# A gated delta rule on one core: wide key and query products, seeded output banks, and work moved between engines

### Which function is being tuned?

```python
value_corrected = attn @ v_beta                      # attn = inverse of the unit triangular matrix
k_cumdecay = attn @ (k_beta * g_exp[..., None])
# for each chunk c:
v_prime = v_c - kcd_c @ state
inter   = (q_c @ state) * ge_c[..., None]
out     = inter + intra @ v_prime                    # intra = masked (q k^T) * decay
state   = state * gel_c[..., None] + (k_c * kd_c).T @ v_prime
```

### What does the change do?

In `delta_heads`:
- **Key and query products.** The keys are held with a copy of the queries on each side (`KQ` has four parts: q, k, k, q). One full 128-column product per head multiplies keys and queries at once by that head's state, into `R[h]`: the key rows land on the head's own partitions, the query rows on the other half. `QS`, the loads of `GE` and the four gate-row stores behind them go. Each product signals by itself (`kss`), and `UU` is formed in two instructions of 64 partitions.
- **Seeded output banks.** ScalarE scales the query rows by the gate (`GEX`, a new kind in `GALL`) and writes them to `OI`; the intra-chunk product then adds to them with `start=False`. Two full products at the start of the stage (`first`) write the banks once, and VectorE clears the columns of chunk 0 (`blank`). The two heads are swapped between the partition halves in `OI`, `SZ` and the output weights.
- **Signals.** Each state product signals by itself (`st`), so the update of head 0 waits for head 0's product alone.
- **Inverse and norm.** The inverse steps move from VectorE to GpSimd; `YN` moves from ScalarE (four instructions) to GpSimd (one).
- **Fill.** TensorE's units take other slots, and in slot n `back` comes before `turn_output` and `project_output` of the visit before.

In `delta_gates` one transpose group, one copy and four stores go and four copies to `GALL` come. In `delta_front` `TO` lies in another buffer.

```diff
@@ delta_gates
-            sp.wait_ge(rows, 2)
-            for tt in range(TB):
-                sp.dma_start(by_head(gerows, tt), rowse[HV * tt:HV * tt + HV, :, :]).then_inc(st, 16)
...
-            pe.wait_ge(acts, 5)
-            for q in range(TB):
-                mm = nc.tensor.transpose(ebank[:, q * P:(q + 1) * P], flat(ge)[:, q * P:(q + 1) * P], C.ident[:, :])
...
-            act.wait_ge(turned, 2)
-            nc.scalar.copy(rowse[:, :, :], ebank[:, :].rearrange("p (q n) -> p q n", q=TB)).then_inc(rows, 1)
             act.wait_ge(cleared, GROUPS)
             for c2, h in pairs:
                 nc.scalar.copy(place(GALL, KDEC0 + h, c2, h), of(kd, c2, h)).then_inc(placed, 1)
+                nc.scalar.copy(place(GALL, GEX, c2, 1 - h), of(ge, c2, h)).then_inc(placed, 1)
@@ delta_heads, sync
-                sp.dma_start(KQ[i % 3][:, :, :, :].rearrange("p c k n -> p (c k n)"), kq_d[i]).then_inc(kql[i % 3], 16)
-                for h in range(GROUPS):
-                    sp.dma_start(GE[i % 2][:, h, :], head_rows(gerows, g, h, P)[:, b * SEQ:(b + 1) * SEQ]
-                                 ).then_inc(gel[i % 2], 16)
+                src = kq_d[i].rearrange("p (c k n) -> p c k n", c=NCH, k=3)
+                sp.dma_start(KQ[i % 3][:, :, 1:4, :], src).then_inc(kql[i % 3], 16)
+                sp.dma_start(KQ[i % 3][:, :, 0, :], src[:, :, 2, :]).then_inc(kql[i % 3], 16)
...
-                    sp.wait_ge(qs, 2 * i)
@@ delta_heads, tensor
+        VALUE_SLOTS = {1: (0, 1), 2: (2,), 3: (3, 4), 4: (5,), 5: (6,), 7: (7,)}
+        GATE_SLOTS = {8: (0,), 9: (1,), 13: (2, 3), 15: (4,), 16: (5,), 17: (6,), 20: (7,)}
...
+            for x in OI:
+                nc.tensor.matmul(x[:, :], C.ident[:, :], XT[:, 0, 0:SEQ], start=True, stop=True).then_inc(first, 1)
...
-                        for h in range(GROUPS):
-                            pe.wait_ge(su, 14 * i + 2 * (c - 1) + h + 1)
-                            mm = nc.tensor.matmul(R[0][hrows(h), 0:HD], kq[:, c, 0, :], S[:, h, :], start=True, stop=True)
-                        mm.then_inc(kss, 1)
-                        for h in range(GROUPS):
-                            nc.tensor.matmul(inter[hrows(h), :], QS[i % 2][:, c, h, :], S[:, h, :], start=True, stop=False,
-                                             skip_group_check=True)
+                if sub == 0 and c > 0:
+                    for h in range(GROUPS):
+                        pe.wait_ge(su, 14 * i + 2 * (c - 1) + h + 1)
+                        nc.tensor.matmul(R[h][:, 0:HD], kq[:, c, 2 - 2 * h:4 - 2 * h, :].rearrange("p k n -> p (k n)"), S[:, h, :],
+                                         start=True, stop=True).then_inc(kss, 1)
...
-                        pe.wait_ge(uu, 7 * i + c)
+                        pe.wait_ge(seeded, 14 * i + 2 * (c - 1) + 1)
+                        pe.wait_ge(uu, 14 * i + 2 * c)
                         src = UU[:, :]
-                    nc.tensor.matmul(R[1][:, 0:HD], UBD[i % 2][:, c, :], src, start=True, stop=True).then_inc(vp, 1)
+                    nc.tensor.matmul(R[0][:, 2 * HD:3 * HD], UBD[i % 2][:, c, :], src, start=True, stop=True).then_inc(vp, 1)
...
-                            mm = nc.tensor.matmul(R[h][:, HD:2 * HD], KD[i % 2][:, c, h, :], VP[c % 2][:, :],
-                                                  start=True, stop=True)
-                        mm.then_inc(st, 1)
+                            nc.tensor.matmul(R[h][:, HD:2 * HD], KD[i % 2][:, c, h, :], VP[c % 2][:, :],
+                                             start=True, stop=True).then_inc(st, 1)
...
-                    mm = nc.tensor.matmul(inter, ITB[i % 2][:, c, :], VP[c % 2][:, :], start=(c == 0), stop=True,
-                                          skip_group_check=True)
+                    mm = nc.tensor.matmul(OI[c // 4][:, at:at + HD], ITB[i % 2][:, c, :], VP[c % 2][:, :], start=False,
+                                          stop=True, skip_group_check=True)
@@ delta_heads, scalar
+                if sub == 0 and c > 0:
+                    if c == 4 and i > 0:
+                        act.wait_ge(yo, 2 * i)
+                    for h in range(GROUPS):
+                        other = hrows(1 - h)
+                        act.wait_ge(kss, 14 * i + 2 * (c - 1) + h + 1)
+                        nc.scalar.activation(OI[c // 4][other, (c % 4) * HD:(c % 4 + 1) * HD], R[h][other, 0:HD], ACT.Copy,
+                                             scale=GALL[other, i // BATCH, i % BATCH, GEX, c:c + 1]).then_inc(seeded, 1)
...
-                    for c in (2 * step - 4, 2 * step - 3):
-                        nc.scalar.activation(YN[:, c, :], YO[q % 2][:, c, :], ACT.Copy, scale=RM[:, c:c + 1]).then_inc(yn, 1)
@@ delta_heads, gpsimd
-                    nc.gpsimd.tensor_tensor(QS[i % 2][:, :, h, :], KQ[i % 3][:, :, 2, :],
-                                            GE[i % 2][:, h, :].rearrange("p (c n) -> p c n", c=NCH), ALU.mult).then_inc(qs, 1)
...
                 nc.gpsimd.tensor_tensor(RM[:, :], MS[:, :], mhalf[:, :], ALU.pow).then_inc(rms, 1)
+                pool.wait_ge(rms, q + 1)
+                if q > 0:
+                    pool.wait_ge(ot, q)
+                nc.gpsimd.tensor_tensor(YN[:, :, :], YO[q % 2][:, :, :], RM[:, :].unsqueeze(2).broadcast_to([P, 4, HD]), ALU.mult
+                                        ).then_inc(yn, 1)
...
+                        k = SLOTS * b + n - 4
+                        if 0 <= k < STEPS and g + 1 < HK:
+                            if k == 0 and g > 0:
+                                pool.wait_ge(ust, 32 * g)
+                            inverse(g + 1, k)
@@ delta_heads, vector
-                    dve.wait_ge(kss, 7 * i + c)
-                    stt(UU[:, :], R[0][:, 0:HD], gate(i, NGE, c), VB[i % 2][:, c, :], ALU.mult, ALU.add).then_inc(uu, 1)
+                    for h in range(GROUPS):
+                        own = hrows(h)
+                        dve.wait_ge(kss, 14 * i + 2 * (c - 1) + h + 1)
+                        stt(UU[own, :], R[h][own, 0:HD], GALL[own, i // BATCH, i % BATCH, NGE, c:c + 1], VB[i % 2][own, c, :],
+                            ALU.mult, ALU.add).then_inc(uu, 1)
...
+                    if q % 2 == 0 and q // 2 + 1 < VISITS:
+                        dve.wait_ge(yo, q + 1)
+                        nc.vector.memset(OI[0][:, 0:HD], 0.0).then_inc(blank, 1)
```

188 lines of the change are left out of this document (77 added, 111 removed).

### Where does the old version spend its time?

How to read it: one execution, slowest core, us unless ns; L and a number is a source line. 1 busy time by engine, 2 the same in 40 slices (tenths; PEclk the granted TensorE clock), 3 DMA queues, 4 the chain that set the end, 5 groups by cost and what they waited for, 6 DMA issues and landing times. The chain is left out here.

```text
span 4140.9 us, 72912 instructions
## 1 busy us (share of the span) xinstructions
PE 3745.5 (90%) x25090; PEld 2705.5 (65%) x25090; DVE 2563.6 (62%) x6909; ACT 2186.4 (53%) x5769; POOL 944.4 (23%) x849
## 2 busy tenths in 40 slices
PE   7989988888985989979999999999999999968777
PEld 4555555555653555568888888888888888845444
DVE  4752478887335899856666666666666666432632
ACT  3741267777114776745666666666666666522222
POOL 0010000000001444443233232332323323221211
PEclk9999999999996999989999999999999999979879
DMA  2010100000004766643333333333333333122012
...
DMA packets 443148, 322.81 MB, mean 78 GB/s; under 512 B 330208, under 2 KB 380064, under 8 KB 440736
## 3 DMA queue, kind: packets, MB, share of 16 engines
q1 hardware_dynamic: 439712, 309.75, 26.1%
...
## 5 line engine op out<-in xcount | busy, mean ns | idle before, releaser
L2481 ACT ACTIVATE d_heads_VP<-d_heads_chain,d_GALL 128x128 f32<-128x128 f32 x512 | 188.7, 368 | 632.8 <-PE d_heads_chain L2375 629.6
L2624 DVE SCALAR_TENSOR_TENSOR d_heads_S<-d_heads_S,d_GALL,d_heads_chain 128x128 f32<-128x128 f32 x768 | 232.6, 344 | 381.3 <-PE d_heads_chain L2382 379.3
L2560 POOL TENSOR_TENSOR d_heads_KD<-d_heads_KR,d_GALL 128x512 f32<-128x512 f32 x256 | 269.9, 1075 | 284.1 <-ACT d_heads_KR L2449 284.1
L637 ACT ACTIVATE b_heads_PR<-b_heads_sc,b_heads_NM 128x128 f32<-128x128 f32 (+3 forms) x512 | 269.3, 534 | 114.2 <-DVE b_heads_NM L701 114.0
L2261 PE MATMUL d_heads_value<-all_XT,d_heads_WVZ 128*128 128x256 f32 x1024 | 294.1, 391 | 17.8 <-POOL d_heads_ZS L2539 17.8
L2406 PE MATMUL d_heads_projected<-d_heads_WO,d_heads_OT 128*128 128x256 f32 x1024 | 288.0, 394 | 20.1 <-ACT d_heads_OT L2500 20.0
L2602 DVE SCALAR_TENSOR_TENSOR d_heads_CY<-d_heads_value,d_CW,d_heads_CY 128x511 f32<-128x511 f32 (+2 forms) x384 | 283.2, 742 | 21.4 <-ACT d_heads_CY L2442 21.3
L2047 DVE SCALAR_TENSOR_TENSOR d_front_CY<-d_front_proj,d_CW,d_front_CY 128x511 f32<-128x511 f32 (+2 forms) x384 | 269.6, 744 | 31.2 <-ACT d_front_CY L1948 26.1
L2283 PE MATMUL d_heads_value<-d_heads_WVZ,all_XT 128*128 128x256 f32 x1024 | 284.6, 380 | 0.2 <-DVE d_heads_CY L2602 0.2
L2382 PEld LDWEIGHTS d_heads_chain<-d_heads_VP,d_heads_KD 128*128 128x128 f32 x1792 | 263.4, 191 | 30.3 <-ACT d_heads_VP L2481 9.2
L2382 PE MATMUL d_heads_chain<-d_heads_VP,d_heads_KD 128*128 128x128 f32 x1792 | 277.2, 277 | 5.7 <-ACT d_heads_VP L2481 5.7
...
## 6 DMA issues: line engine op xcount, KB each, us to landing
...
d_heads_GE<-d_gerows SPq DMA_DIRECT2D x128, 256.0 KB, 5.3
...
d_heads_ITB<-d_it SPq DMA_DIRECT2D x128, 128.0 KB, 2.9
...
```

The lines of the kernel that those rows point to most:

```text
L637: nc.scalar.activation(PR[p % 3][j][:, at:at + w], SC[p % 2][j][:, at:at + w], ACT.Exp, bias=NM[:, u % 2, t, slot:slot + 1], scale=-1.0 if ...
L2560: nc.gpsimd.tensor_tensor(KD[i % 2][:, 4 * q:4 * q + 4, h, :], KR[q][:, :, :], decay, ALU.mult).then_inc(kds, 1)
L2624: stt(S[:, h, :], S[:, h, :], gate(i, GEL0 + h, c), R[h][:, HD:2 * HD], ALU.mult, ALU.add).then_inc(su, 1)
```

### How long did it take before?

| | us |
|---|---|
| three runs | 4143.36, 4137.34, 4141.33 (median 4141.33) |
| the profiled execution | 4142.65 |
| its span, first to last instruction | 4140.9 |
| TensorE busy over the span | 3745.5 (90%) |
| VectorE, ScalarE, GpSimd busy | 2563.6, 2186.4, 944.4 |

### What was expected?

Bound: the ring (3.23 us a chunk) and TensorE's own order (3.54), close together. Visits of 26.74 plus reserves, 27.15 for 28.64: 4142.65 - 63 x 1.49 + 1.9 - 7 x 0.18 = 4049, as median 4048 us; range 3980 to 4125.

### What happened to the run time?

New time over old: 0.9834, so faster.

The changed kernel takes 4074.50 us (median of 4 runs, 4062.19 to 4075.08) where the kernel before took 4142.34 beside it (4 runs, 4137.34 to 4149.72): ratio 0.9834, 95% interval 0.9819 to 0.9848. The profiled execution is 4074.39 us with a span of 4072.6. The forecast was 4048; the gain is 68 us and not 93.

The account below looks back on a forecast made before the run.

Parts of the forecast that it names:

- the ring: Per-chunk dependency loop: `S` update, key products, `UU`, `UBD` product, `VP` copy, state products; 3.23 us a turn before the change.
- step 7-0: From `VP` of chunk 7 to `VP` of the next visit's chunk 0, which needs no state: 2.18 us.
- the lateness of chunk 5: ScalarE's squares delay the seeds to 2.05 us; two SiLU copies then precede `VP`; state products start at 3.92.
- Rival (a): ScalarE costs less: seeds at 0.25 us, squares fitting their gaps, no reserve; 26.1 us a visit, 3982 us; chance 0.15.
- rival (b): ScalarE becomes the bound: seeds stand ahead of SiLU copies, these ahead of `VP`; 1 us a visit, 4111 us; chance 0.17.
- Rival (c): The inverse on GpSimd makes it slower: decides from 0.96 us a step, 4237 us at 1.1; chance 0.08.
- Rival (d): Nothing moves: wide key products release `UU` later and the seeds eat the rest; 4138 us; chance 0.04.
- Each at the whole one's 0.35, overlapping as the two `S` updates do: Price of the two half-height `UU` instructions on VectorE: done at 2.13 us into the chunk, before TensorE's fill ends at 2.40.
- a plain chunk: A chunk with one fill unit in the last gap, where `VP` decides: 3.34 us, forecast for chunks 1, 2, 3 and 6.
- The reserves: Added to each visit: 0.15 us for late `RM` and `YN` on GpSimd, 0.25 for half the reckoning's remaining shortfall before.
- Bare ring 3.05 for 3.23: In the last visit, without fill, a turn falls from 3.23 to 3.05 us, saving 7 x 0.18.
- Half of the 1.0 I put to the inverse: The same reckoning gave the old visit 27.6 us for 28.64 measured; half the 1.0 was laid to VectorE's inverse steps.

Follow-up runs that it names:

- experiments 7: The changed kernel with the two SiLU copies of slot 15 on ScalarE moved to slot 16, behind the `VP` copy of chunk 5: 4030.10 us.
- 12: The changed kernel with those SiLU copies in slot 16 and `TO` copied in four parts, each once its eight columns are final: 4014.32 us.
- Experiments 1: The changed kernel with the 60 inverse steps per group back on VectorE in their old slots: 4171.94 us.
- 2: The kernel before with only the inverse moved to GpSimd: 4101.20 us.
- Experiment 5: The changed kernel with a third half-height `UU`-like instruction, into a scratch tile, between the two real ones: 4175.38 us.
- experiment 4: The changed kernel without the seeds; the intra-chunk product overwrites its columns, so the earlier state's share of the output is missing: 4004.18 us.
- 8: The changed kernel with `TO` copied in four parts, in slots 17, 19, 20 and 23 of a group's third visit: 4061.82 us.
- 9: The changed kernel with SiLU copies in slot 16 and `TO` in four parts, slots 17, 18, 23 of the third visit and 3 of the fourth: 4048.66 us.
- 10: The changed kernel with `YN` back on ScalarE as four instructions per half visit in the old slots: 4070.12 us.

### Why was the prediction right, and where it was off?

**What held.** TensorE was relieved, the ring became the bound, and the direction and the range were right. The step 7-0 (2.18 forecast, 2.16 measured) came out of TensorE's order as computed, the lateness of chunk 5 behind squares, seeds and SiLU (4.07, 4.18) and `TO` (+1.2 in every fourth visit, +1.2) out of ScalarE's; experiments 7 and 12 show both causes by removing them. Rival (a) fell with the seeds at 0.33 and the squares where they were, rival (b) because the seeds are late in chunk 5 alone. Rival (c) needed 0.96 us a step; the longest steps take 0.67 and 0.62. Rival (d), nothing moves, fell with the 68 us. The Trainium skill (GPSIMD Engine Reference, Performance versus the Vector engine) would keep such work on VectorE. Experiments 1 and 2 decide against that here: an add of 240 elements is slower there (0.67 for the 0.39 that it takes on VectorE), but no wait of TensorE, VectorE or ScalarE in the list for 2000 to 3500 us is for it, while on VectorE the steps stand in the ring. The prediction's "no VectorE instruction with two SBUF inputs is left" is not quite so: `MS` (128x4, 0.16 us) reads `MS` and `GALL`, but it stands off the ring.

**The steps that failed.**
- "Each at the whole one's 0.35, overlapping as the two `S` updates do": the pair of `UU` takes 0.73, not 0.61. With `UBD` released 0.11 and not 0.05 after it, `UBD` starts behind `UU` and not behind TensorE's fill: a plain chunk is 3.42, not 3.34. Experiment 5 shows that `UU` sets it, and experiment 4, with the same pair but the load 0.05 behind it, gives 3.36: 0.06 of the 0.08 go with the later hand-over. In steps 1-2 and 3-4 the convolution adds another 0.08, which the sum did not have. In step 0-1 `UU` starts 0.49 and not 0.42 behind the first key record, in a chunk in which VectorE has a second wait, for `VB`; the cause of these 0.07 is not shown. For chunk 5 the sum puts 0.06 between the end of `VP` and the state products where the plain chunk has 0.15; with 0.15 step 4-5 would have been 4.16. Over the eight steps the sum is short by 27.54 - 26.74 = 0.8 us.
- The reserves: 0.15 for GpSimd's lateness was nothing, and 0.25 for the rest too little. That the 0.15 still helped is luck: it stood for something that did not happen. Over the first 63 visits (28.677 us each before, 27.563 after) the gain is 1.11 a visit and not 1.49, and 63 x 0.38 = 24 of the 25 us missing between 4049 and the 4074.4 of the profiled execution. The last visit makes 2 more, and outside the recurrence 0.9 us are lost where +1.9 was forecast.
- "Bare ring 3.05 for 3.23": in the last visit the ring takes 3.25. The second half of `UU` and the later hand-over (0.38 and 0.06) are about won back elsewhere in the ring, by the wide products and split signals, it seems; no run separates them. That visit takes 23.9 us from its first to its last `VP` for 23.0 before, where -1.3 was forecast. Of this 0.7 are one step of 3.92: there TensorE's granted clock is 0.50, the lower of its two levels (1.2 and 2.4 GHz), and four key records take 1.22 us for 0.75. Just before, with no fill, TensorE was busy 1.28 of 2.5 us (3552.0 to 3554.5). In experiments 1, 7, 8, 9 and 10 the granted clock stays at 1.00 in this visit and it takes 23.2. The gates' +1.9 can't be told from the 4 us by which the two profiled executions differ ahead of that stage.

```profile
3554.60:3558.00 3.40, 2.94 (x14) 2.50 (x12) 1.20 (x4) 1.19 (x4) 0.70 (x1) 0.50 0.02 5
...
3570.74 0.37 ACT L2461 ACTIVATE d_heads_VP<-d_heads_chain,d_GALL 128x128 f32<-128x128 f32 x1 [0.69 <-PE d_heads_chain L2345]
...
3573.99 0.37 ACT L2461 ACTIVATE d_heads_VP<-d_heads_chain,d_GALL 128x128 f32<-128x128 f32 x1 [0.69 <-PE d_heads_chain L2345]
```

- "Half of the 1.0 I put to the inverse", 32 us: taken alone it is 39, but in the changed kernel 97. The forecast did not suffer, since its new chunk had no inverse step in it; what was misread is which part carries the gain. Likewise the new slots were costed as a consequence of the products, not as the 176 us without which the wide products lose.

Not settled: what exactly makes the hand-over 0.11 instead of 0.05, and why the clock falls in the last visit of some kernels and not of others.
